# Query parts of the second narrow attention moved to GpSimd, half a query projection moved ahead

### What is the reference?

```python
def narrow_attention(x, ctx, Wq, Wk, Wv, Wo, rope):      # L0_xattn (rope), L2_xattn (no rope)
    h = layernorm(x)                                     # (8, 128, 512)
    q = (h @ Wq).reshape(8, 128, 32, 16)
    k = (ctx @ Wk).reshape(8, 128, 8, 16)
    v = (ctx @ Wv).reshape(8, 128, 8, 16)
    if rope:
        q = q * cos + rotate_half(q) * sin
        k = k * cos + rotate_half(k) * sin
    k, v = repeat(k, 4), repeat(v, 4)                    # 4 query heads per key head
    p = softmax(q @ k.T / sqrt(16))
    return x + (p @ v).reshape(8, 128, 512) @ Wo
```

### Which lines change?

In the second narrow attention VectorE no longer writes the low slot of the queries. ScalarE writes the high slot once and a float32 copy `qn` of the queries; GpSimd copies the high slot to the third slot and subtracts the high part from `qn` into the low slot. The query bank is released after ScalarE's two operations. In both narrow attentions the first two of four chunks (six matmuls) of the query projections of tiles 2 and 3 move from the first two steps of tiles 0 and 1 to the end of the step before, behind the transposition of the maxima, with a wait for ScalarE's reading of the maxima in bank `Q`.

```diff
 PROJ_Q_AT = {0: (0,), 1: (1, 2, 3)}
+LATE_Q_AT = {0: (2,), 1: (3,)}
...
# SyncE, turn_narrow
-                sp.wait_ge(nb_qparts if n == 0 else nb_qlo, b + 1)
+                sp.wait_ge(nb_qparts, BB + 1)
...
# GpSimd
-            def q_lo(b):
-
-                pool.wait_ge(nb_qhi, b + 1)
+            def q_lo(n, b):
+
+                pool.wait_ge(nb_qhi, n * B + b + 1)
+                if n:
+                    pool.tensor_copy(q_part_slots[:, 2], q_part_slots[:, 0])
                 pool.tensor_tensor(q_part_slots[:, 1], qn[:, :].rearrange("p (m c d) -> p m c d", m=2, d=ND),
                                    q_part_slots[:, 0], ALU.subtract).then_inc(nb_qparts, 1)
...
                     k_lo(0)
+                else:
+                    q_lo(n, 0)
...
-                    if rope and g == 4 and p < B:
-                        q_lo(p)
+                    if g == (4 if rope else 3) and p < B:
+                        q_lo(n, p)
...
# TensorE, proj_q
                         if b:
-                            pe.wait_ge(nb_rope_q if n == 0 else nb_qlo, b)
+                            pe.wait_ge(nb_rope_q if n == 0 else nb_qhi, n * B + b)
                         if b >= 3:
                             pe.wait_ge(ng_max, (n * B + b - 1) * G)
+                        if b in (2, 3):
+                            pe.wait_ge(nb_max_rows_act, n * B + b - 1)
...
-                    if g in PROJ_Q_AT and p < B:
-                        proj_q(p, PROJ_Q_AT[g])
+                    q_at = LATE_Q_AT if p in (2, 3) else PROJ_Q_AT
+                    if g in q_at and p < B:
+                        proj_q(p, q_at[g])
...
                         turn_max(f)
+                    if g == 7 and b <= 0:
+                        proj_q(p + 1, (0, 1))
...
# ScalarE, q_part
-                    for slot in (0, 2):
-                        op = act.activation(q_part_slots[:, slot], src.rearrange("p (m c d) -> p m c d", m=2, d=ND), ACT.Copy,
-                                            scale=scale)
+                    parts = src.rearrange("p (m c d) -> p m c d", m=2, d=ND)
+                    op = act.activation(q_part_slots[:, 0], parts, ACT.Copy, scale=scale)
+                    if rope:
+                        op = act.activation(q_part_slots[:, 2], parts, ACT.Copy, scale=scale)
+                    else:
+                        op = act.activation(qn[:, :], src, ACT.Copy, scale=scale)
...
# VectorE
-                        dve.wait_ge(nb_qhi, BB + 1)
-                        for m in range(2):
-                            op = dve.scalar_tensor_tensor(q_part_slots[:, 1, m], heads(bank[Q][:, m * 256:(m + 1) * 256], 16),
-                                                          0.25 * UNSCALE, q_part_slots[:, 0, m], ALU.mult, ALU.subtract)
-                        op.then_inc(nb_qlo, 1)
...
-                    if not rope and g == 3 and p < B:
-                        q_part(p)
```

More of the change, by code:

```diff
@@ L506, in build @@
             sem(n) for n in ("nb_vhi", "nb_qhi", "nb_khi", "nb_ohi", "ng_exp"))
-        (nb_vlo, nb_rope_q, nb_rope_k, nb_qlo, nb_klo, nb_max_hi, nb_max_lo, nb_max_rows, nb_inv, nb_on, nb_olo,
+        (nb_vlo, nb_rope_q, nb_rope_k, nb_klo, nb_max_hi, nb_max_lo, nb_max_rows, nb_inv, nb_on, nb_olo,
          nb_y, ng_max) = (
-            sem(n) for n in ("nb_vlo", "nb_rope_q", "nb_rope_k", "nb_qlo", "nb_klo", "nb_max_hi", "nb_max_lo",
+            sem(n) for n in ("nb_vlo", "nb_rope_q", "nb_rope_k", "nb_klo", "nb_max_hi", "nb_max_lo",
                              "nb_max_rows", "nb_inv", "nb_on", "nb_olo", "nb_y", "ng_max"))
@@ L707, in narrow @@
                     roped_k(0)
-                    q_lo(0)
+                    q_lo(n, 0)
                     k_lo(0)
+                else:
+                    q_lo(n, 0)
                 for j in range(-G, UNITS):
@@ L859, in scores @@
                     if 1 <= b < B - 1 and e == 5:
-                        pe.wait_ge(nb_rope_q if n == 0 else nb_qlo, b + 2)
+                        pe.wait_ge(nb_rope_q if n == 0 else nb_qhi, n * B + b + 2)
                     ch, two = divmod(e, 2)
@@ L870, in turn_max @@
                     if b == 0:
-                        pe.wait_ge(nb_rope_q if n == 0 else nb_qlo, 2)
+                        pe.wait_ge(nb_rope_q if n == 0 else nb_qhi, n * B + 2)
                     for to in (S0, Q):
@@ L1979, in q_part @@
                     BB = n * B + b
[L1980 to L1986, removed]
-                        dve.wait_ge(nb_qhi, BB + 1)
-                        for m in range(2):
-                            op = dve.scalar_tensor_tensor(q_part_slots[:, 1, m], heads(bank[Q][:, m * 256:(m + 1) * 256], 16),
-                                                          0.25 * UNSCALE, q_part_slots[:, 0, m], ALU.mult, ALU.subtract)
-                        op.then_inc(nb_qlo, 1)
+                    cs, sn = cosw[:, b, :].unsqueeze(1), sinw[:, b, :].unsqueeze(1)
+                    dve.wait_ge(nb_projq, BB + 1)
+                    if b:
+                        dve.wait_ge(nb_qn, b)
+                    products(heads(bank[Q][:, :], 32), heads(rope_a, 32), heads(rope_b, 32), cs, sn, 32, nb_rope_q)
                 def products(s3, a3, b3, cs, sn, h, done):
@@ L2068, in add @@
                     tile_stats(b, nb_y, BB + 1)
-                q_part(0)
                 if rope:
+                    q_part(0)
                     k_rope(0)
```

### What did one profiled run look like?

One profiled execution on the slowest core, in us unless ns is written; L12 is line 12 of the kernel. 1 busy time (PEld: TensorE's weight loads), 2 busy tenths in 40 slices (PEclk: granted clock), 3 DMA queues, 4 the chain that ended last, 5 costly groups with the idle time before them and its releaser, 6 DMA issues.

```text
span 2107.9 us, 39938 instructions
## 1 busy us (share of the span) xinstructions
PE 1967.9 (93%) x13904; PEld 1136.3 (54%) x13904; DVE 1591.5 (76%) x4123; ACT 1348.0 (64%) x3913; POOL 207.1 (10%) x217
## 2 busy tenths in 40 slices
PE   4898999999999999999976799999899999999779
PEld 2554444466666666666644465444555555555444
DVE  7787555787777777777777687767898898988873
ACT  5774111387777777777753684444788888888621
POOL 4781000000000000000000463000000000000020
PEclk8999999999999999999998998999999999999999
DMA  5420102144444444443440330211134333333201
GB/s 188 111 57 31 60 30 71 51 92 95 93 83 100 106 83 93 87 110 73 91 94 11 81 81 2 100 51 51 50 67 94 87 77 89 66 90 85 63 6 41
DMA packets 320232, 157.65 MB, mean 75 GB/s; under 512 B 309792, under 2 KB 309792, under 8 KB 312992
## 3 DMA queue, kind: packets, MB, share of 16 engines
q1 hardware_dynamic: 320032, 155.09, 31.1%
HBM read 77.44 MB, written 2.10 MB: 38 GB/s over the span
## 4 chain that ended last, share of the span: by engine, by line
PE 57%; DVE 25%; ACT 9%; issue 5%; POOL 3%; DMA 1%; ACTq 0%; SPq 0%; POOLq 0%; DVEq 0%
PE bank L766 53%; ACT hid L1736 4%; DVE hid L2357 3%; DVE masked L2316 3%; DVE negmax L2320 2%; DVE x L2329 2%; DVE oT_lo L2347 2%; DVE wa_lo L1850 2%; POOL pT L702 1%; ACT bd_hi L1613 1%; ACT probs L1695 1%; ACT k L1632 1%; DVE negmax_n L2025 1%; DVE stats L1873 1%; DVE wo_lo L1850 1%
## 5 line engine op out<-in xcount | busy, mean ns | idle before, releaser
L766 PE MATMUL bank<-xnT_hi,wa_hi 128*128 128x512 f16 x736 | 278.8, 379 | 4.7 <-PE bank L766 1.8
L766 PE MATMUL bank<-xnT_hi,wa_lo 128*128 128x512 f16 x736 | 278.8, 379 | 0.0
L766 PE MATMUL bank<-xnT_lo,wa_hi 128*128 128x512 f16 x736 | 278.8, 379 | 0.0
L766 PE MATMUL bank<-wo_hi,oT_hi 128*128 128x512 f16 x576 | 221.7, 385 | 27.7 <-DVE oT_lo L2347 26.4
L2357 DVE SCALAR_TENSOR_TENSOR hid<-probs,inv_total,hid 128x256 f16<-128x256 f32 (+1 forms) x512 | 179.9, 413 | 81.7 <-ACT hid L1736 81.7
L766 PE MATMUL bank<-wo_lo,oT_hi 128*128 128x512 f16 x576 | 221.7, 385 | 0.0
L766 PE MATMUL bank<-wo_hi,oT_lo 128*128 128x512 f16 x576 | 221.2, 384 | 0.0
L766 PE MATMUL bank<-wa_hi,xnT_hi 128*128 128x512 f16 (+3 forms) x640 | 203.9, 324 | 8.9 <-DVE wa_lo L1850 3.6
L766 PE MATMUL bank<-wa_lo,xnT_hi 128*128 128x512 f16 (+3 forms) x640 | 203.7, 324 | 0.0
L766 PE MATMUL bank<-wa_hi,xnT_lo 128*128 128x512 f16 (+3 forms) x640 | 203.5, 324 | 0.0
L1695 ACT ACTIVATE probs<-bank,negmax,rms_r 128x256 f32<-128x256 f32 x256 | 141.0, 561 | 93.8 <-DVE negmax L2313 93.8
(11 more groups left out here) (259 smaller groups left out, 4802.0 us busy)
## 6 DMA issues: line engine op xcount, KB each, us to landing
raw<-in_w_qkv_dram SPq DMA_DIRECT2D x18, 1536.0 KB, 6.9
raw<-in_w_out_dram SPq DMA_DIRECT2D x18, 1024.0 KB, 5.2
raw<-in_w_ffn_dram SPq DMA_DIRECT2D x15, 1024.0 KB, 4.9
pT<-hid SPq DMA_TRANSPOSE x256, 3.0
raw<-in_w_ffn0d_dram SPq DMA_DIRECT2D x7, 512.0 KB, 3.5
x<-in_x_dram SPq DMA_DIRECT2D x4, 512.0 KB, 10.7
expert_b<-in_ctxT_dram SPq DMA_DIRECT2D x4, 512.0 KB, 13.1
expert_b<-in_expert_b_dram SPq DMA_DIRECT2D x1, 2048.0 KB, 8.5
```

The source lines that it names most:

```text
L766: mm = pe.matmul(dst, l, r, start=start and k == 0, stop=stop and k == n - 1)
```

### How fast was the old version?

| What | Value |
|---|---|
| median of three runs | 2109.25 us |
| profiled execution | 2109.68 us, span 2107.9 us |
| TensorE busy | 1967.9 us, 93% |
| VectorE busy | 1591.5 us, 75% |
| ScalarE busy | 1348.0 us, 64% |
| GpSimd busy | 207.1 us, 10% |
| granted TensorE clock, mean | 0.979 |

### What did the forecast say?

The prediction took TensorE to set the pace in the second narrow attention once the first tiles are through. Its terms, 1.1 - 0.6 - 2.5 + 0.8 - 1.8 = -3 us, gave 2106.2 us, range 2101 to 2111.

### What happened to the run time?

About level: a run takes 0.37% more time than it did.

The changed kernel took 2116.81 us (median of ten runs, 2113.3 to 2118.71) beside 2107.51 us for the kernel before on the same chip. The ratio is 1.0037, 95% interval 1.0028 to 1.0046: slower by about 8 us (the two medians differ by 9.3 us). The profiled execution took 2115.86 us, its span 2114.0 us beside 2107.9 us.

The account below looks back on a forecast made before the run.

Parts of the forecast that it names:

- The load argument: GpSimd, later tiles: about 2 us more load per tile stays below the tile's 14.2 us, delaying single probability parts: +0.8 us.
- The gain of 2.5 us from a freed VectorE: Second attention: two VectorE operations (0.76 us per tile) removed, so 3.5 us of row-maxima waits mostly go: -2.5 us.
- most of TensorE's idle time: Second attention: two waits up to 2.3 us for spread maxima, eight up to 0.5 us for row maxima.
- The start's delay: Tile 0, ahead of the transposes: GpSimd's copy and subtraction replace VectorE's 0.76 us on the path: +1.1 us.
- 0.6 us at tile 1: Tile 1, in a stretch that VectorE sets: VectorE's 0.76 us is saved: -0.6 us.
- The moved matmuls: Both narrow attentions: six matmuls fill the spread-maxima wait, about 1 us of the first, little in the second: -1.8 us.
- The slower outcome: Second attention: GpSimd sets pace, six tiles wait over 1 us each, late turned scores 1.3 us twice; 2117 us; chance 0.08.

### Why was the prediction wrong?

The forecast was 2106.2 us, a gain of 3 us with 2101 to 2111 as the range; the kernel took 2116.81 us beside 2107.51 us. **The main cause: GpSimd's copy and subtraction for the queries stand in its queue ahead of the low part of step 4's probabilities, TensorE reaches the product that needs this part with nothing else to do, and waits 1.4 us in each tile.** Doing the same copy and subtraction into an unused buffer at that place, in the kernel before, made four tiles take 62.70 us instead of 56.87, and the changed kernel takes 62.69. ("Four tiles" is the stretch from tile 2 to tile 6, by the starts of GpSimd's small subtraction on the row maxima, `max_parts`, which runs once per tile; "the front" is the stretch from GpSimd's memset that opens the second attention to tile 1's `max_parts`.) TensorE's instruction at which the tile stands still, in the changed kernel's timeline:

```profile
1232.65 2.28 POOL L705 TENSOR_TENSOR pT<-probs,pT 128x512 f16<-128x512 f32 x2
...
1233.86 0.18 PE L771 MATMUL bank<-v_hi,pT 128*128 128x17 f16 x1 [1.38 <-POOL pT L705]
```

All of TensorE's waits in the four tiles (total us, times, longest us), in the kernel before and in the changed one:

```profile
PE bank L864 <- DVE negmax_n L2025: 1.9, 4, 0.5
```

```profile
PE bank L771 <- POOL pT L705: 5.5, 4, 1.4
PE bank L771 <- POOL qT_lo L705: 1.8, 4, 0.4
```

Term by term:

- **The load argument failed, and it is the step that made the prediction wrong.** It said that about 2 us more per tile keep GpSimd below the length of a tile and so cost 0.8 us in all. The sizes were right (0.61 and 1.16 us; GpSimd was busy 44.85 of 62.69 us in four tiles), and the conclusion was not: what counts is how late the next result in the queue becomes, and what its reader has to do meanwhile. With the copy alone as unused work, 0.61 us, a tile grew by 0.34 us: low parts had about 0.3 us of room. The new work was 1.77 us long, and tiles grew by 1.45 us. From tile 1 to tile 7 that was 6.6 us (90.25 against 83.70 us). Put into GpSimd's wait ahead of step 2, the same work cost 0.69 us per tile ((59.62 - 56.87) / 4); the subtraction alone there, with VectorE copying, 0.18 us, and that kernel was level with the kernel before (ratio 1.0006, 0.9996 to 1.0016).
- **The gain of 2.5 us from a freed VectorE was not there.** It was to come from waits for row maxima, behind VectorE's part of the queries. Leaving the low part of the queries out altogether gave four tiles in 56.86 us instead of 56.87. The 1.9 us of waits for row maxima turned into 1.8 us of waits for GpSimd's low part of step 2, which came as late. A wait's size bounds what its removal can bring; it doesn't promise it. The prediction also called these waits and those for the spread maxima most of TensorE's idle time; they were 7.6 of the 15.1 us of waits listed from 1157 to 1265 us.
- **The start's delay was sized rightly, and the sum had no term for the clock.** The forecast was 1.1 us for tile 0, less 0.6 us at tile 1, which no run measured apart. The first transpose was issued 1.0 us later by the timeline (3.47 us after the memset, 2.47 before), and the product that waits for the transposes began 1.0 us later (9.23 against 8.20 us after it); TensorE's wait for them grew by more, from 2.9 to 4.7 us, because its projections ahead of it started 0.8 us earlier. But the front took 31.87 us instead of 29.54, and the granted clock had a mean of 0.66 from 1160 to 1180 us instead of 0.83: about 13.6 us at 1.2 GHz instead of 6.8 us. With tile 0's parts made by VectorE again, and all else as changed, the wait was 2.9 us, the mean 0.91, the front 3.9 us shorter (27.99 against 31.87 us) and the ratio 1.0022 instead of 1.0037.
- **The moved matmuls may have done what was said, and no more can be told.** Six matmuls were to fill a wait for the spread maxima and to gain 1.8 us. Alone they gave a ratio of 0.9991 (0.9977 to 1.0005), which holds both that gain and none. In the second attention's front, TensorE's waits for the spread maxima fell from 4.1 to 3.0 us with them, and from the memset to tile 2 it took 42.94 us instead of 43.85. In the first attention, kernels that change nothing there took 107.6 to 111.4 us from tile 0 to tile 7, and this one 110.6 us, so nothing can be read there.

In the two profiled executions the tiles (6.6 us) and the front (2.3 us) make up 8.9 us, beside 9.3 us between the medians; the rest of the program differs between executions by some us as well, and the two profiled spans are 6.1 us apart.

The slower outcome had been named: over 1 us of waiting for low parts in each of six tiles, and 1.3 us twice for turned scores that come late, 2117 us. Its first part is what happened. Its second part was not seen: with the matmuls moved alone four tiles took 56.86 us and the front was shorter, and the lower clock at the front took its place in the sum. That its number was met so closely is luck. It had a chance of 0.08, because GpSimd's spare time in a tile was taken for room. Of the time GpSimd sat idle, most was spent waiting for exponentials, not between results that were already due; the 1.75 us wait stood just ahead of the crowded place, and the work was put behind it.

The Trainium skill, Perfetto Trace Analysis, "Identifying the Most-Contended Engine", would find the engine to work on by the highest occupancy. In the changed kernel's four tiles that is TensorE by its matmuls' busy time (88%; VectorE 81%, ScalarE 75%), and GpSimd, whose queue set the length of the tile, had the lowest of the four (72%): the occupancies alone do not show what holds TensorE up. The section behind it, "Optimization Strategy", says to look for the gaps of the engine under study and for what ends them; the wait of 1.38 us above is such a gap, and the runs agree with it.

What stays open: what sets the granted clock at the front. In the changed kernel it stayed at 1.2 GHz longer after the wait of 4.7 us, but this was not tried apart from moving tile 0's work, and without the low part of the queries the mean from 1160 to 1180 us was 0.74 with a wait of only 2.9 us. Totals of one kernel spread by some 5 to 15 us between runs, so that differences of 2 us were read from stretches of the trace, one trace of each kernel, and not from totals.

### What carries over to other kernels?

Before work is put on an engine that looks idle, read its timeline through one period and ask which result stands next in its queue, how late that may be, and whether its reader has other work; spare time elsewhere in the period is no room. Put the work into a wait that exists, ahead of the operation that waits, or measure it first as unused work in the old kernel: that run costs little and gave the length of four tiles to 0.01 us. When a wait is to be removed, leave the work out once to see whether another chain is waiting just behind.

### What did the runs show of the hardware?

GpSimd copied 128x512 float16 values in 0.61 us, about half of its 1.16 us for the subtraction of the same shape from float32, although the conversion of a quarter of the elements had taken 1.02 us in the kernel before. The Trainium skill, GPSIMD Engine Reference, "Engine selection", holds two-input operations on GpSimd to be about twice as slow as on VectorE and one-input operations to run roughly at line rate. No run here has both engines subtract the same operands: VectorE's former low part, read from the query bank in two operations, took 0.76 us beside GpSimd's 1.16 us. The 1.02 us of the conversion, a one-input operation that took longer than the copy of four times as many elements, do not fit the second half of that sentence.

Where GpSimd's low parts of steps 4 and 5 run back to back, a small VectorE operation took seven times as long. The first line is from the kernel before, the second from the changed one:

```profile
1229.72 0.17 DVE L2037 TENSOR_SCALAR max_scaled<-negmax_n 128x32 f32<-128x32 f32 x1
```

```profile
1233.76 1.20 DVE L2043 TENSOR_SCALAR max_scaled<-negmax_n 128x32 f32<-128x32 f32 x1
```

It ends at 1234.96 us, just behind GpSimd's second low part (1234.93 us), and it took 1.20 us in each of the four tiles, with the unused copy and subtraction too; with the query parts ahead of step 2 it took 0.17 us. So VectorE, with eight operations fewer, was busy 50.80 us in the changed kernel's four tiles instead of 47.07, and its busy time is no measure of its work there. That it waits for GpSimd's instruction to end is read from these times and was not tried apart. It didn't set the tile: with the unused work TensorE's waits for row maxima stayed at 1.9 us in four tiles.
